# Stacking query and key pieces in blocks of 16 neighbouring partitions instead of every sixth partition

## The edit

Slot s of a stack no longer takes partitions s, s + 6, s + 12, ..., s + 90, but the 16 neighbouring partitions 16 s to 16 s + 15. The same function gives the destination of all stacking transfers, of queries and of keys, so the rows of both operands move alike and each score sums the same 96 products in another order of rows. The number of transfers, their sizes, their sources, their order and all waits stay as they are.

```diff
         def slot(st, s):
 
-            return st[s:MROW:SLOTS, :, :].rearrange("d (h m) n -> d h (m n)", m=2)
+            return st[s * DH:(s + 1) * DH, :, :].rearrange("d (h m) n -> d h (m n)", m=2)
```

## What the kernel has to compute

```python
h = _L0_tok_ref(x, W, gamma)                      # (4, 256, 256)
z = _layernorm(h)
zn = (z - mu) / jnp.sqrt(var + 1e-05) * ln_w + ln_b
qkv = (zn @ W_qkv + b_qkv).reshape(b, n, 3, H, DH)      # H = DH = 16
q, k, v = (qkv[:, :, i].transpose(0, 2, 1, 3) for i in range(3))
scores = jnp.einsum('bhqd,bhkd->bhqk', q, k) * scale
attn = jax.nn.softmax(scores, axis=-1)
msa = jnp.einsum('bhqk,bhkd->bhqd', attn, v)
h = h + (z + msa_cat @ W_proj + b_proj)
h = h + _L0_ffn_ref(_layernorm(h), ...)           # router, top 2 of 8, gelu experts
```

## Baseline

| | before |
|---|---|
| time, median of 3 runs (lowest to highest) | 276.03 us (275.98 to 276.67) |
| profiled execution: its own time / its span | 276.03 us / 273.9 us |
| PE busy (share of the span) | 218.9 us (80%) |
| DVE, ACT, POOL busy | 168.2, 143.1, 104.7 us |
| granted TensorE clock, mean | 0.894 of full speed |
| chain that ended last | PE 57%, DVE 20%, ACT 7%, issue 7%, DMA 4% |
| scores, L1061: PE matmuls / their waits | 26.0 us in 128 / 11.4 us |

### One profiled run, no edit

How to read it: one execution, slowest core, us unless ns; L and a number is a source line. 1 busy time by engine, 2 the same in 40 slices (tenths; PEclk the granted TensorE clock), 3 DMA queues, 4 the chain that set the end, 5 groups by cost and what they waited for, 6 DMA issues and landing times.

```text
span 273.9 us, 4609 instructions
## 1 busy us (share of the span) xinstructions
PE 218.9 (80%) x1696; PEld 178.2 (65%) x1696; DVE 168.2 (61%) x396; ACT 143.1 (52%) x275; POOL 104.7 (38%) x98
## 2 busy tenths in 40 slices
PE   0617447569757899999899979998999699889996
PEld 0517422155535788659786875697868457779995
DVE  1584988958645875526979755069797402646324
ACT  1203921325302638596575566875655777358352
POOL 6027399980000325263415333534154201413340
PEclk9965955558965899999999999999999999979999
DMA  7694800000450000000431000005210000001001
GB/s 203 237 424 175 228 5 0 2 2 0 112 172 0 0 4 0 7 0 2 135 97 38 3 4 0 2 1 151 81 38 5 2 2 0 0 2 38 4 0 38
DMA packets 10237, 15.18 MB, mean 55 GB/s; under 512 B 1040, under 2 KB 9496, under 8 KB 9832
## 3 DMA queue, kind: packets, MB, share of 16 engines
q1 hardware_dynamic: 9640, 13.68, 15.2%
q10 hardware_dynamic: 432, 0.83, 1.2%
q0 software_dynamic: 144, 0.39, 0.5%
HBM read 7.45 MB, written 1.05 MB: 31 GB/s over the span
## 4 chain that ended last, share of the span: by engine, by line
PE 57%; DVE 20%; ACT 7%; issue 7%; DMA 4%; POOL 2%; SPq 1%; ACTq 0%; DVEq 0%; POOLq 0%
PE bank L983 21%; PE bank L1214 8%; PE bank L1109 6%; DVE neg_max L735 5%; PE bank L1061 4%; PE bank L1093 4%; PE bank L1220 4%; PE bank L1004 3%; DMA x_raw<-xT_dram 2%; ACT stage_i L484 2%; DVE m_rem L749 2%; PE bank L1175 2%; DMA q_st<-piece 2%; ACT L469 1%; DVE stats L626 1%
## 5 line engine op out<-in xcount | busy, mean ns | idle before, releaser
L341 POOL TENSOR_TENSOR g_lo<-stage_o,g_hi 128x512 fp32r<-128x512 f32 x31 | 40.6, 1311 | 86.3 <-ACT g_hi L532 58.5
L484 ACT ACTIVATE stage_i<-bank 128x512 f32<-128x512 f32 x64 | 34.6, 593 | 22.9 <-PE bank L1093 22.9
L735 DVE TENSOR_REDUCE neg_max<-bank 128x2 f32<-128x512 f32 x64 | 41.6, 684 | 5.9 <-PE bank L1061 5.3
L983 PE MATMUL bank<-x2T_hi,wi_hi 128*128 128x256 f32 x128 | 38.3, 300 | 0.0
L983 PE MATMUL bank<-x2T_lo,wi_hi 128*128 128x256 f32 x128 | 36.7, 287 | 0.0
L983 PE MATMUL bank<-x2T_hi,wi_lo 128*128 128x256 f32 x128 | 36.6, 286 | 0.0
L1061 PE MATMUL bank<-k_st,q_st 96*128 96x256 bf16 x128 | 26.0, 322 | 11.4 <-DVE neg_max L735 6.1
L526 ACT ACTIVATE stage_o<-bank,cols 128x256 f32<-128x256 f32 x64 | 26.8, 473 | 9.2 <-PE bank L983 9.0
L765 DVE SCALAR_TENSOR_TENSOR stage_o<-bank,gate,stage_o 128x256 f32<-128x256 f32 x46 | 20.1, 477 | 14.2 <-PE bank L1220 14.2
L1214 PE MATMUL bank<-wo_hi,g_hi 128*128 128x256 f32 x128 | 27.6, 297 | 0.4 <-DVE stage_o L765 0.4
L1093 PE MATMUL bank<-q_st,k_st 99*128 99x256 bf16 x128 | 22.9, 294 | 5.2 <-ACT stage_i L484 3.8
(11 more groups left out here) (137 smaller groups left out, 451.3 us busy)
## 6 DMA issues: line engine op xcount, KB each, us to landing
q_st<-piece SPq DMA_DIRECT2D x24, 128.0 KB, 2.3
k_st<-piece SPq DMA_DIRECT2D x21, 128.0 KB, 2.3
stage_i<-w_in_dram SPq DMA_DIRECT2D x1, 2048.0 KB, 8.9
stage_o<-w_out_dram SPq DMA_DIRECT2D x1, 2048.0 KB, 13.6
x_raw<-xT_dram SPq DMA_DIRECT2D x4, 336.0 KB, 3.6
stage_a<-w_attn_dram SPq DMA_DIRECT2D x1, 1032.0 KB, 8.6
out_dram<-stage_o SPq DMA_DIRECT2D x3, 256.0 KB, 2.2
rowp<-row_params_dram ACTq DMA_DIRECT2D x1, 384.0 KB, 6.2
```

Source lines behind the costliest of these rows:

```text
L341: pool.tensor_tensor(g_lo[e % 2][:], g[e % 2][:], g_hi[e % 2][:].bitcast(F32), ALU.subtract).then_inc(s_glo, 1)
L484: act.activation(probs[:, h % (2 * G), :, :], both(ps_t[h % 2]), ACT.Exp, scale=SCALE).then_inc(s_exp, 1)
L735: dve.tensor_reduce(neg_max[:, :, h], both(ps_s[h % 2]), AX, ALU.max, negate=True).then_inc(s_max, 1)
L983: mm = pe.matmul(o, w, x, start=(i == 0), stop=(i == len(pairs) - 1))
```

## Measured

Slower: a run takes 4.3% more time than it did.

| | before | after |
|---|---|---|
| time, median (lowest to highest) | 276.05 us (275.98 to 276.67) | 288.13 us (285.86 to 288.60) |
| profiled execution: its own time / its span | 276.03 / 273.9 us | 290.25 / 288.1 us |
| stacking transfers, issue to landing, median (`q_st` / `k_st`) | 2.3 / 2.3 us | 3.7 / 5.9 us |

The change makes the kernel slower: the ratio is 1.0433 with a 95% interval of 1.0394 to 1.0473, some 12 us.

What follows compares the result with a forecast made beforehand. Late landings of stacking transfers were to be exposed on PE, the busiest engine, with matmul time unchanged. About 5 us, taken between 8 us (queued) and 2.4 us (overlapping), on 276.05 us before gave 281 us, range 275.8 to 288.

Steps and rivals of the forecast that it cites:

- The matmuls take the same time: Matmuls of the scores: same shape, no instruction added or removed, so they should take the same time.
- Packed writers get in each other's way: Stacking transfers: engines writing a block of 16 neighbouring partitions, which reaches four of 16 ports, hinder each other.
- the guess that this doubles the time: Stacking transfers: packing doubles each from about 0.5 us to 1.1 us, longer than the 0.72 us between issues.
- the term for the late landing: First scores of each image wait for later last stacking transfers: about 5 us in all, between 8 and 2.4 us.
- transfers to different blocks that overlap: Low case of the late landing: only each image's last transfers are late, by 0.6 us, 2.4 us in all.
- The full term of 8 us: Twelve transfers take 13.4 us, not 11.0: some 2.4 us more for images 0 and 1 each, 1.5 to 2 for 2 and 3.
- PE has almost no slack for images 2 and 3: Before the scores of images 2 and 3, expert products fill PE's wait; a later landing is nearly all exposed.

## Looking back

### Why the prediction was wrong

The direction and the mechanism were right, the size was not: 281 us was forecast with a range up to 288, and 288.13 us was measured, just over the upper end.

**The main cause.** A stacking transfer that writes 16 neighbouring partitions keeps the next one waiting for 1.08 us, longer than the 0.72 us between two issues, so twelve in a row take 15.0 us from the first issue to the last landing and the first scores of every image are late. The number that shows it is the stretch from first issue to first scores, 15.0 to 15.2 us in all four images, where it was 9.0, 11.0, 12.4 and 12.4 us; TensorE's idle time before the scores rose from 11.4 to 24.5 us, and its busy time hardly (218.9 to 220.6 us). With slots of 16 rows at a step of 2, as many bytes, transfers and matmuls as in the change, the ratio to the kernel before was 0.9969 (0.9922 to 1.0017), and with half of the slots packed it was 1.0007 (0.9958 to 1.0057).

**"The matmuls take the same time" held.** The scores took 26.0 us before and 26.4 after.

**"Packed writers get in each other's way" held, and so did the guess that this doubles the time.** The DMA engines were busy for 0.43 x 13 = 5.6 us over the twelve transfers of image 2 before and for 0.72 x 15.3 = 11.0 us after, and in image 1 the packed transfers landed 1.08 us apart, where 1.1 us had been guessed. The stretch of image 2 in the kernel after; the last three numbers are granted clock, DMA share and GB/s:

```profile
136.00:151.30 15.30, 11.12 (x91) 10.48 (x90) 12.29 (x37) 9.39 (x21) 4.17 (x3) 1.00 0.72 103
```

Transfers measured alone show why: rows in the same group of four partitions, or 32 apart, share one path, and with 16 KB to a row four rows to a path took 4.1 us and two took 2.8 to 3.1, whatever the number of rows and the height. By the page "SBUF — State Buffer" of the Trainium skill (section "Door 1: The DMA port swizzle"), 16 neighbouring partitions reach 4 of 16 ports, at 32 bytes and 850 MHz each; an estimate from these figures is 128 KB / (4 x 27.2 GB/s) = 1.2 us for a transfer. The 1.08 us measured from landing to landing are a tenth less.

**The step that failed: the term for the late landing, taken as 5 us in all.** It lay midway between 8 us, for transfers that queue one behind the other, and 2.4 us, for transfers to different blocks that overlap, so that only the last ones are late. They did not overlap: in the queries' half no two neighbours in the queue write to the same paths, and still its last four transfers in image 1, issued 0.64 us apart, landed 1.0 us apart.

The full term of 8 us was also undersized, for two reasons. It took 13.4 us for the stretch of an image, which is twice the engines' 6.7 us of image 1 and holds no time to the first landing (3.3 us in image 1), and it set this against 11.0 us, which does hold it; 15.0 to 15.2 us were measured. (The 6.7 us in turn counted a 336 KB load of the next input as well, so the two slips partly cancelled; image 2, without such a load, had 5.6.) And it took 11.0 us for image 0 too, which had 9.0 us, since three of its transfers are issued by GpSimd beside SyncE's.

What each image cost, by the profiles before and after:

- Image 0: the first scores came 6.0 us later against the first issue, not 2.4. More than half of it was swallowed: before, the second run of scores waited until 39.30 us for the row maxima, which VectorE, until then busy with a normalization (`zn<-u`), began at 38.56 us. By the first issue of image 1, 2.8 us were left (72.68 - 69.42, less the 0.44 us by which this profile lags from the start).
- Image 1: the first scores came 4.2 us later (15.2 for 11.0), and 3.4 us were passed on to the first issue of image 2.
- Images 2 and 3: the first scores came 2.6 us later each (15.0 for 12.4), where 1.5 to 2 had been reckoned.

That makes 2.8 + 3.4 + 2.6 + 2.6 = 11.4 us, for 12.1 us between the medians. With the packed layout for images 2 and 3 alone the kernel took 1.0202 times the time of before (1.0117 to 1.0286), some 5.6 us, which bears out the second half of the sum.

**"PE has almost no slack for images 2 and 3" held in the main.** The slack was 1.1 us: the last transfer of image 2, issued at 138.5 us, landed 2.3 us later, at 140.8 us, and the first scores began at 141.88 us. After the change PE stood idle for 2.5 us before the scores of each.

**Not in the sum: the clock.** In the profiled execution image 2 lost 3.7 us more after its late scores: 16.65 us from the first scores to the next issue of maxima (151.18 to 167.83) for 12.92 before (141.88 to 154.80). Busy time by stretch of the kernel after, behind the gap of image 2 and then behind that of image 3; the last three numbers are granted clock, DMA share and GB/s:

```profile
148.00:151.20 3.20, 0.70 (x7) 0.50 (x7) 2.35 (x15) 2.05 (x6) 0.00 (x0) 1.00 0.56 54
151.20:154.40 3.20, 3.20 (x22) 3.17 (x23) 1.29 (x2) 0.83 (x2) 0.00 (x0) 0.74 0.02 5
154.40:159.40 5.00, 4.45 (x25) 3.05 (x25) 2.93 (x6) 2.84 (x7) 3.76 (x3) 0.83 0.15 49
159.40:164.40 5.00, 5.00 (x32) 4.71 (x29) 3.40 (x6) 0.84 (x2) 1.00 (x1) 0.66 0.01 3
...
209.00:211.80 2.80, 0.33 (x3) 0.12 (x2) 2.32 (x15) 1.69 (x4) 0.00 (x0) 1.00 0.48 49
211.80:215.00 3.20, 3.20 (x28) 3.17 (x28) 1.31 (x3) 1.10 (x3) 0.00 (x0) 1.00 0.00 0
```

Behind the idle 2.5 us of image 2 the clock was 0.74, 0.83 and 0.66, part of the time the lower of its two levels; behind an equal gap in image 3 it stayed full. That the gap brought the drop is not shown. The clock also fell at this place of image 2 in two executions in which no transfer was late: with the rows at a step of 2 (first row), and in a further execution of the layout of before, the one with the single transfers behind its end (second row).

```profile
145.00:150.00 5.00, 4.79 (x25) 3.52 (x25) 4.62 (x9) 1.67 (x4) 3.43 (x3) 0.78 0.15 52
```

```profile
145.00:150.00 5.00, 4.59 (x26) 3.04 (x25) 4.97 (x9) 2.37 (x6) 3.72 (x3) 0.84 0.16 52
```

Part of the loss came back near the end, where the same work met a lower clock before (first row) and a full one after (second row):

```profile
240.00:247.00 7.00, 6.30 (x38) 5.78 (x39) 2.63 (x7) 4.29 (x10) 1.28 (x1) 0.76 0.01 2
```

```profile
255.60:261.30 5.70, 5.01 (x39) 4.57 (x40) 2.65 (x7) 4.32 (x10) 1.27 (x1) 1.00 0.01 3
```

That gave back 1.4 us. So the profiled difference adds up: 11.4 us of late scores, 0.4 us of lag from the start and 3.7 - 1.4 us of clock are 14.1 us, for 14.2 us between the two spans (288.1 - 273.9). How much of the difference between the medians the clock makes is not settled.

### What to carry to other kernels

When a transfer inside the memory writes few partitions, count how many of its rows fall into the same group of four partitions (a partition 32 further on counts to the same group): up to two rows is nearly free, four rows doubled the engines' time here. Twelve such transfers in a row add up, and the burst has to be compared as a whole with the stretch in which nobody waits for it, since below that stretch a slower layout costs nothing at all. A step of 2 was already enough, so a layout can be kept compact and still spread its writes.

### What the runs showed of the hardware that had not been expected

- Transfers of one queue whose blocks lie on different paths did not overlap: they landed 1.0 us apart though issued 0.64 us apart, and a burst of twelve took 15.0 to 15.2 us, in four bursts whose issues alone took between 6 and 10 us.
- The volume hardly matters beside the sharing: 64 KB to 4 neighbouring partitions took 4.09 us, 256 KB to 16 partitions at a step of 6 took 3.01 us.
- Behind one gap of 2.5 us in TensorE's work the clock was 0.66 to 0.83 for 13 us, and behind an equal gap 60 us later it was full; at the same place of image 2 it fell to 0.78 and 0.84 in two executions that had no such gap.
